# First join's table waits at use, first expert's weights in four places, last join's weights loaded in the recurrence

**Profiler page.** One profiled execution on the slowest core, in us unless ns is written; L12 is line 12 of the kernel. 1 busy time (PEld: TensorE's weight loads), 2 busy tenths in 40 slices (PEclk: granted clock), 3 DMA queues, 4 the chain that ended last, 5 costly groups with the idle time before them and its releaser, 6 DMA issues. The chain is left out here.

```text
span 3408.1 us, 46565 instructions; the slowest of 8 cores (3363.4 to 3408.1 us)
## 1 busy us (share of the span) xinstructions
PE 2567.3 (75%) x14656; PEld 1109.0 (33%) x14656; DVE 1709.1 (50%) x2257; ACT 1275.7 (37%) x1826; POOL 1048.5 (31%) x695
## 2 busy tenths in 40 slices
PE   4999944789983354997796899994166825799998
PEld 2433312323221122443343444442122312344443
DVE  2344424645541124766574677875799755210011
ACT  2688833668782121111121121222623424412221
POOL 0000000133320015775585688882053420000000
PEclk8999976889996676998898999997577969899999
DMA  7210134410016773778859876214522329610011
GB/s 151 49 28 28 28 85 139 161 39 28 25 32 131 180 108 62 143 141 151 156 107 168 147 129 116 34 26 129 186 48 45 56 58 231 149 50 24 26 50 44
DMA packets 119802, 314.44 MB, mean 92 GB/s; under 512 B 56703, under 2 KB 57343, under 8 KB 108800
## 3 DMA queue, kind: packets, MB, share of 16 engines
q0 software_dynamic: 68032, 176.83, 29.7%
q1 hardware_dynamic: 51536, 134.63, 13.3%
HBM read 1189.84 MB, written 76.47 MB: 372 GB/s over the span
## 5 line engine op out<-in xcount | busy, mean ns | idle before, releaser
L1646 PE MATMUL M_ps<-B_ws,M_xT 128*128 128x512 bf16 x2496 | 585.6, 389 | 88.3 <-DVE B_ws L1711 80.4
L1711 DVE COPY B_ws<-B_ws 128x8192 bf16 (+1 forms) x304 | 527.7, 1774 | 131.4 <-DMA B_ws<-b_w,R_all 129.3
L1646 PEld LDWEIGHTS M_ps<-B_ws,M_xT 128*128 128x128 bf16 x2496 | 247.3, 100 | 406.1 <-issue 132.2
L1686 ACT ACTIVATE M_sil<-M_ps 128x512 f32<-128x512 f32 x156 | 93.2, 598 | 562.8 <-PE M_ps L1646 513.9
L1674 PE MATMUL M_pso<-B_ws,M_gT 128*128 128x512 bf16 x1248 | 299.1, 383 | 3.2 <-DVE M_yb L1738 3.1
L1563 POOL DMA_INDIRECT B_ws<-b_w,R_all x156 | 251.5, 1612 | 160.4 <-DVE B_ws L1711 117.1
L439 ACT ACTIVATE B_E<-B_S 128x1024 bf16<-128x1024 f32 (+1 forms) x320 | 273.5, 896 | 61.0 <-PE B_S L373 57.2
L439 ACT ACTIVATE A_E<-A_S 128x1024 bf16<-128x1024 f32 (+1 forms) x320 | 275.6, 896 | 55.1 <-PE A_S L373 52.0
L1570 POOL DMA_INDIRECT B_ws<-b_w,R_all x156 | 253.5, 1625 | 62.6 <-issue 45.6
L1975 PE MATMUL D_pso<-D_wo,D_inter 128*128 128x512 bf16 x1024 | 221.7, 379 | 4.1 <-ACT D_inter L1993 4.1
L2019 DVE TENSOR_TENSOR D_pso<-D_pso,D_wobias 128x1024 f32<-128x1024 f32 x16 | 19.7, 1233 | 363.4 <-PE D_pso L1975 363.4
(11 more groups left out here) (319 smaller groups left out, 3918.9 us busy)
## 6 DMA issues: line engine op xcount, KB each, us to landing
xm<-J_x SPq DMA_DIRECT2D x48, 512.0 KB, 3.5
J_x<-xm SPq DMA_DIRECT2D x32, 512.0 KB, 7.6
H_x<-xin SPq DMA_DIRECT2D x16, 512.0 KB, 4.4
A_rb<-z_rcps SPq DMA_DIRECT2D x64, 128.0 KB, 3.4
J_x<-xin SPq DMA_DIRECT2D x16, 512.0 KB, 5.1
z_r<-J_ru SPq DMA_DIRECT2D x16, 512.0 KB, 2.6
B_rb<-z_rcps SPq DMA_DIRECT2D x64, 128.0 KB, 2.9
W_r<-z_r SPq DMA_DIRECT2D x16, 512.0 KB, 8.2
```

Of the source, the lines that this page charges most:

```text
L1646: mm = t.matmul(ps[s % 2][:], xT[:, dt * 128:(dt + 1) * 128], ws[:, WSPAN + o:WSPAN + o + CH], start=(dt == 0), stop=(dt == NDT - 1))
L1686: s.activation(out=sil[:], in_=ps1[k % 2][:], func=AF.Silu).then_inc(sil_done.h, 1)
L1711: cp = v.tensor_copy(out=ws[:, WSPAN + o:WSPAN + o + n], in_=ws[:, o:o + WSPAN + n][:, bass.ds(at[m], n)])
```

**Starting point.**

| what | us |
|---|---|
| three runs | 3441.65, 3489.99, 3607.62 (median 3489.99) |
| profiled execution, own time | 3409.73 |
| profiled execution, span of the slowest core | 3408.1 |
| first matmuls: first join L722, second join L1289, experts L1646, last join L969 | 485.3, 1066.9, 1330.0, 2791.2 |
| last start of the experts' matmuls L1646 | 2329.9 |

**Task.**

```python
x = x + _layernorm(_L0_attn_ref(_layernorm(x), ...))   # 16 heads, causal
x = x + _layernorm(_L0_ffn_ref(_layernorm(x), ...))    # below
x = x + _layernorm(_L1_attn_ref(_layernorm(x), ...))   # RWKV recurrence, then @ W_o
x = x + _layernorm(_L1_ffn_ref(_layernorm(x), ...))    # top-1 of 8 LoRA experts

def _L0_ffn_ref(x, ln1_w, ln2_w, wqkv, wo, gate_w, w13, w2):
    h = _rmsnorm(x, ln1_w)
    qkv = jnp.einsum('bsh,oh->bso', h, wqkv)
    ...                                   # rotary q and k, causal attention, 16 heads on 4
    x = x + jnp.einsum('bso,ho->bsh', attn, wo)
    h = _rmsnorm(x, ln2_w).reshape(-1, HID)
    logits = jnp.einsum('th,eh->te', h, gate_w)
    ...                                   # top 2 of 8, weights normalised
    for e in range(E):
        g = jax.nn.silu(h @ w1.T) * (h @ w3.T)
        out = out + jnp.einsum('tf,hf->th', g, w2[e]) * wfull[:, e:e + 1]
    return x + out.reshape(B, S, HID)
```

**Modification.** The first join waits for the tables where they are used and issues the later weights as its tiles advance. The first expert's quarters are loaded in four places: quarter 3 late in attention B, quarter 0 beside the route's tiles, quarter 1 after the last tile, quarter 2 in the experts' stage. The last join's and the gate's weights are loaded while the recurrence ends. In the route ScalarE's copy of the turned tile now stands ahead of the norm of a later tile.

```diff
 def stage_attend(...)          # POOL
+                if late_loads:
+                    g.wait_ge(*qk_done(NU))
+                for n, dst, src, sig in late_loads:
+                    g.wait_ge(*ex_done(n))
+                    g.dma_start(out=dst, in_=src).then_inc(sig.h, 16)
...
 def stage_join_qkv(...)        # POOL
                 g.dma_start(out=wv[:], in_=W["wvT"]).then_inc(wv_ld.h, 16)
-                g.dma_start(out=wq[:], in_=W["wqT"]).then_inc(wq_ld.h, 16)
+                half = NDT * D // 2
+                for i in range(2):
+                    g.wait_ge(*x_done(i + 1))
+                    g.dma_start(out=wq[:, i * half:(i + 1) * half],
+                                in_=W["wqT"][:, i * half:(i + 1) * half]).then_inc(wq_ld.h, 16)
+                g.wait_ge(*x_done(3))
                 g.dma_start(out=wk[:], in_=W["wkT"]).then_inc(wk_ld.h, 16)
+                g.wait_ge(*x_done(4))
+                g.dma_start(out=turn[:], in_=W["turn"]).then_inc(tab_ld.h, 16)
                 g.dma_start(out=cosf[:], in_=W["cosF"]).then_inc(tab_ld.h, 16)
+                g.wait_ge(*x_done(5))
                 g.dma_start(out=sinf[:], in_=W["sinF"]).then_inc(tab_ld.h, 16)
-                g.dma_start(out=turn[:], in_=W["turn"]).then_inc(tab_ld.h, 16)
...
-                y.dma_start(out=lw[:], in_=W["ln1"]).then_inc(lw_ld.h, 16)
                 for i in range(NX):
                     y.dma_start(out=xr[i][:], ...).then_inc(x_ld[i].h, 16)
+                    if i == 0:
+                        y.dma_start(out=lw[:], in_=W["ln1"]).then_inc(lw_ld.h, 16)
...
             def _(v):
-                v.wait_ge(*lw_ld(1))
-                v.wait_ge(*tab_ld(3))
...
                     if 0 <= i < NTT:                # i = k - 3
+                        if i == 0:
+                            v.wait_ge(*lw_ld(1))
...
+                        if u == 0:                  # k = 10
+                            v.wait_ge(*tab_ld(3))
...
+def first_part(ws, Z, c, p):
+    half = W13C // 2
+    o, n = WSPAN + c * SLABC + p * half, W2C if p == 2 else half
+    src = Z["w2"][c][0:128, :] if p == 2 else Z["w13"][c][0:128, p * half:(p + 1) * half]
+    return ws[:, o:o + n], src
...
 def stage_wo_route(...)        # POOL
-                for c in range(4):
-                    o = WSPAN + c * SLABC
-                    g.dma_start(out=ws[:, o:o + W13C], in_=Z["w13"][c][0:128, :]).then_inc(ws_ld.h, 16)
-                    g.dma_start(out=ws[:, o + W13C:o + SLABC], in_=Z["w2"][c][0:128, :]).then_inc(ws_ld.h, 16)
+                for p in range(3):
+                    g.wait_ge(*r_done(3 * p + 2))
+                    part(0, p)
                 g.wait_ge(*b_st(1))
                 for q in range(NG):
+                    if q == NG - 1:
+                        g.wait_ge(*r_done(NTT))
+                        for p in range(3):
+                            part(1, p)
                     g.wait_ge(*six_done(q + 1))
...                             # ScalarE: the copy ht <- ptr of tile k - 3 moved
...                             # ahead of the square, Ln and Exp of tile k
 def stage_moe(...)             # POOL
                 rows(0)
-                g.wait_ge(*ws_ld(8))
+                for c in range(2, 3):
+                    for p in range(3):
+                        dst, src = first_part(ws, Z, c, p)
+                        g.dma_start(out=dst, in_=src).then_inc(ws_ld[c].h, 16)
                 for c in range(4):
+                    if c == 2:
+                        rows(1)
+                    g.wait_ge(*ws_ld[c](3))
                     part13(WSPAN, c, Rt.first(), w13_first[c])
                     part2(WSPAN, c, Rt.first(), w2_first[c])
-                rows(1)
...
 def stage_recur(...)           # POOL, last round but one
+                    if u == NREC - 1:
+                        g.wait_ge(*r_mm(NREC))
+                        g.dma_start(out=wo[:], in_=W["woT"]).then_inc(wo_ld.h, 16)
+                        g.dma_start(out=gate.gw[:], in_=gate.W["gateAT"]).then_inc(gate.gw_ld.h, 16)
...
 def stage_join(...)            # POOL, TensorE
-                    g.dma_start(out=wo[:], in_=w_h).then_inc(w_ld.h, 16)
-                        g.dma_start(out=gate.gw[:], in_=gate.W["gateAT"]).then_inc(gate.gw_ld.h, 16)
...
-                if gate is not None:
-                    t.wait_ge(*gate.gw_ld(1))
...
+                        if i == 0:                  # i = k - 6
+                            t.wait_ge(*gate.gw_ld(1))
...
 def build_fused_program()
                      loads=((wo[:], WB["woT"], wo_ld),),
+                     late_loads=[(n, *first_part(ws, Z, 3, p), ws_ld[3]) for p, n in enumerate((282, 300, 308))])
```

More of the change, by code:

```diff
@@ L269, in col_of, with stage_attend @@
     return max(0, kb - qc * 4) * 128
-def stage_attend(K, tag, U, wq, wk, wk_cols, qb, kb_, vals, nv, attn_o, sums, rcps, rope=None, loads=()):
+def stage_attend(K, tag, U, wq, wk, wk_cols, qb, kb_, vals, nv, attn_o, sums, rcps, rope=None, loads=(),
+                 late_loads=()):
     nc = K.nc
@@ L748, in _ @@
                         if m == 0:
-                            t.wait_ge(*wq_ld(1))
+                            t.wait_ge(*wq_ld(2))
                             t.wait_ge(*wk_ld(1))
@@ L860, in stage_join_qkv @@
             K.end(r_st[i], (NTT + 2 - i) // 3)
-        for q in (lw_ld, wv_ld, wq_ld, wk_ld):
+        for q in (lw_ld, wv_ld, wk_ld):
             K.end(q, 1)
+        K.end(wq_ld, 2)
         K.end(tab_ld, 3)
@@ L873, with __init__ @@
     COLS = NEXP + 32
-    def __init__(self, K, es, es_j, W, pri_h):
+    def __init__(self, K, es_j, W, pri_h):
         self.W, self.pri_h = W, pri_h
@@ L881, in __init__, with stage_join @@
         self.gw_ld, self.c_ld = K.gsig("gw_ld"), K.sig("gc_ld", 16)
-        self.wi = K.sb(es, "D_wi", [128, 32 * 1024], BF16)
         self.wi_ld = [K.gsig(f"wi_ld{r}") for r in range(8)]
-def stage_join(K, tag, xin, xnew, dst, src=None, w_h=None, y_sb=None, r_out=None, rms_w=None, gate=None):
+def stage_join(K, tag, xin, xnew, dst, src=None, wo=None, w_ld=None, y_sb=None, r_out=None, rms_w=None,
+               gate=None):
     nc = K.nc
@@ L895, in stage_join @@
         P, Q = Pipe(K, es, tag + "p"), Pipe(K, es, tag + "q")
-        w_ld, lw_ld = K.gsig("w_ld"), K.sig("lw_ld", 16)
+        lw_ld = K.sig("lw_ld", 16)
         x_ld = [K.sig(f"x_ld{i}", 16) for i in range(NX)]
@@ L902, in stage_join @@
         if src is not None:
-            wo = K.sb(es, tag + "_wo", [128, NDT * D], BF16)
             py = [K.ps(es, f"{tag}_py{i}", [128, D]) for i in range(2)]
@@ L933, in _ @@
                     y.dma_start(out=lw[:], in_=rms_w).then_inc(lw_ld.h, 16)
-                if gate is not None:
-                    y.dma_start(out=gate.gb[:], in_=gate.W["gate_b"]).then_inc(gate.c_ld.h, 16)
-                    y.dma_start(out=gate.pri[:], in_=gate.pri_h).then_inc(gate.c_ld.h, 16)
                 for i in range(NX):
@@ L1082, in stage_join @@
             K.end(gate.c_ld, 2)
-        K.end(w_ld, 1 if src is not None else 0)
+        if src is not None:
+            K.end(w_ld, 1)
         K.end(lw_ld, 1 if r_out is not None else 0)
@@ L1235, in _, with part @@
                 g.dma_start(out=tri[:], in_=Z["tris"]).then_inc(t_ld.h, 16)
-                for c in range(4):
-                    o = WSPAN + c * SLABC
-                    g.dma_start(out=ws[:, o:o + W13C], in_=Z["w13"][c][0:128, :]).then_inc(ws_ld.h, 16)
-                    g.dma_start(out=ws[:, o + W13C:o + SLABC], in_=Z["w2"][c][0:128, :]).then_inc(ws_ld.h, 16)
+                def part(c, p):
+                    dst, src = first_part(ws, Z, c, p)
[3 more added lines that the diff above has]
+                    part(0, p)
                 g.wait_ge(*b_st(1))
                 for q in range(NG):
+                    if q == NG - 1:
+                        g.wait_ge(*r_done(NTT))
+                        for p in range(3):
+                            part(1, p)
                     g.wait_ge(*six_done(q + 1))
@@ L1463, in _ @@
                 for k in range(NTT + 6):
+                    i = k - 3
+                    if 0 <= i < NTT:
+                        s.wait_ge(*tr_done(i + 1))
+                        if i >= 2:
+                            s.wait_ge(*lg_done(i - 1))
+                        s.activation(out=ht[i % 2][:], in_=ptr[i % 2][:],
+                                     func=AF.Identity).then_inc(out_done.h, 1)
                     if k < NTT:
@@ L1476, in _ @@
                                      scale=-0.5).then_inc(rr_done.h, 1)
[L1477 to L1483, removed]
                     i = k - 5
@@ L1888, in stage_ffn @@
         m1, key = K.sb(es, "D_m1", [128, NTT], F32), K.sb(es, "D_key", [128, NTT], F32)
-        at = K.at["D_inter"]
-        assert at + 6144 <= K.at["D_xf"] and K.at["D_pri"] + 512 <= at + 2 * NF * CH
+        at = K.at["D_inter"] + 8192
```

(34 more changed lines are left out.)

**Forecast.** Transfers, not TensorE, bound the three places changed: 34 + 7 + 42 + 14 = 97 us, less 20 to 25 given back, about 75 of 3490 us net; predicted 3405 us, range 3340 to 3475.

**Effect.** The kernel now needs 3.0% less time.

The changed kernel takes 3325.18 us (median of 4 runs, 3320.26 to 3614.37) beside 3465.82 us for the kernel before (median of 4, 3416.64 to 3607.62). The ratio is 0.9702, with a 95% interval of 0.9627 to 0.9777: 3.0% faster. (On some executions one die ran at a lower clock; the ratios leave them out.) The profiled execution took 3327.56 us, span 3326.0 us.

What follows compares the result with a forecast made beforehand.

Steps and rivals of the forecast that it cites:

- The first join: First join, third tile: TensorE stands 37.5 us for VectorE's table wait, next tile 3.3; waiting at use gains 34 us.
- The second join's loads: Second join: VectorE's 54.3 us wait for a 512 KB tile beside four expert quarters falls to 12.1, gaining 42 us.
- the 12.1 us of the next tile: Second join: VectorE's idle time at the following tile, taken as the wait without the four quarters' transfers.
- The small table: Second join's start: first matmul, held by this table, comes 10 us after the first POOL transfer; about 7 us goes.
- The quarter loaded late in attention B: Attention: the quarter of the first expert loaded there should cost nearly nothing.
- The give-back: Quarters beside route tiles, ahead of slot-table scatters and in the experts' first block cost 20 to 25 us together.
- The forecast's 20 us a quarter: First expert's weights: each of four quarters takes about 20 us, an estimate from the tile held 81 us.
- its 81 us: Second join: the four quarters held a tile until 1141.9, 81 us after their issue.
- The last join: Weights issued at 2774.5, first matmul at 2791.2; loading them in the recurrence's tail leaves some 3 us, gaining 14.

**Why the prediction was right, and which step of it missed.**

**The second join is the main cause, the first and the last join the rest.** The change brought 3.0% (ratio 0.9702, interval 0.9627 to 0.9777), about 100 us of some 3,410. The stretches, as medians of the eight cores and taken from a second profile of the changed kernel, add up to that: the second join's output projection gained 91 us (208.5 to 117.3), by two causes, the weights' loads spread out and ScalarE's new order; the first join gained 35 us (211.1 to 176.3), the way to the last join 17 us (458.3 to 441.0); the stretches behind the second join gave back 26 + 14 us. The sum with the small ones is 98 us.

**The first join was right.** Forecast: VectorE's wait for tables that it uses nine tiles later is all on the path, 34 us. Measured: 35 us in the stage. With that join alone put back in the changed kernel, its stretch grew by 32 us and the last feed-forward started 34 us later.

**The second join's loads were right in kind, and too small.** Forecast: the stop of 54.3 us behind 24 MB of weights shrinks to the 12.1 us of the next tile, 42 us. With the loads spread and ScalarE's old order kept, the output projection took 152.7 instead of 208.5 us: 56 us. The prediction took the 12.1 us as a wait without weights. They were a second stop behind the same weights: the last transfer was issued at 1061.5 and landed 92.6 us later, at 1154.1, and the wait ended at 1156.4. In a steady tile of the kernel before VectorE waits 7.6 us, and for TensorE's matmul; against that the two stops are 46.7 + 4.5 = 51 us. Kernel before, the weights' issues and their times from issue to landing:

```profile
L1239 POOL DMA_DIRECT2D B_ws<-b_w x4: 557/580/602, 1058.3 to 1061.5; - x4
...
DMA to landing us min/median/max: 32.9/63.6/92.6
```

The Trainium skill, "DMA: Bandwidth & Descriptors", section "Queues, rings and completion order", says that each DMA engine takes turns between the queues it has work for, packet by packet. The trace agrees: a tile's load issued on SyncE's queue at 1110.2 landed after 31.3 us, at 1141.5, slowed but ahead of the weights that POOL's queue had been given at 1061.5; the 512 KB transfers of these tiles took from 4.1 to 51.5 us to land in the kernel before.

**The step that missed: the sum had no term for ScalarE's order.** The diff moved ScalarE's copy of the turned tile ahead of the square of a later tile, and the prediction gave it no price. It is worth 35 us of the output projection in the changed kernel (152.7 us with that order put back, 117.3 without) and 40 us in the kernel before (208.5 to 168.5), where the move alone brought the time to 0.9911 (0.9882 to 0.9941). The reason was in the trace of the kernel before: TensorE waited 117.6 us in all for that copy, 57.3 us of it in the one stop behind the weights and 60.3 us in twelve other waits, and each steady tile took 10.0 us although TensorE worked only 5.3 us of it on the projection. A copy of a tile turned long ago stood behind a square that needs the newest tile's sum, so that TensorE's next tile waited for a round through VectorE and ScalarE. With the copy ahead, tiles came 4.2 us apart where they were at hand; 1.7 us of that gain are the matmuls themselves, 5.30 us a tile at a granted clock of 0.83 before and 3.61 us at 1.00 after.

**The small table holds the first matmul in both kernels.** Forecast: the first matmul of the second join waits for a small table that stands with the weights, 7 us to be had. Measured: it still waits for that table, with no weights around it, and comes 8.5 us after the stage's first POOL transfer, before 10.2 us. The weights had cost it 2 us, not 7. The quarter loaded late in attention B was forecast to cost nearly nothing; the stretch that ends at this matmul takes 368.8 us instead of 365.2, about 4 us more, and in each of six profiles with that quarter it is 368.8 to 379.0 where the two without it have 364.0 and 365.2. With the first join as before it was 371.4, so the first join does not cause it; the quarter alone was not tried.

**The give-back was undersized: 20 to 25 us forecast, 40 us measured.** The stretch from the last output projection to the first slot tile grew from 56 to 82 us and the one from there to the first expert matmul from 2 to 16 us. Two quarters are 29 us of it: with both moved behind the first rows the two stretches shrank by that, while the experts' matmuls took 35 us longer. The prediction had let half of each displaced quarter be hidden, in a first block where it read the DMA engines as busy for nine tenths; from 1330 to 1360 they were busy for 0.61, and still only 9 of the two quarters' 38 us were hidden, as POOL waits for a quarter to land before it gathers (issued at 1222.8, the gather let go at 1242.0, 19 us). The forecast's 20 us a quarter is close to that, though its 81 us ended before the fourth quarter had landed. The other 11 us stay with both quarters gone. Some 8 of them lie before the last scatter of the slot table, which goes out 42 us after the last projection instead of 34: the projection got faster, the routing work behind it did not. What sets its pace was not tried.

With one quarter moved behind the last scatters, the first stretch stayed at 85 us, though the wait for the scatters fell from 22.5 to 6.6 us: DRAIN, the instruction with which POOL closes the stage and which holds all engines, grew from 3.3 to 23.9 us, as the quarter had to land first. A quarter is 6.3 MB in float32, in 19 us some 330 GB/s. The Trainium skill, "DMA: Bandwidth & Descriptors", section "Specifications", states about 358 GB/s as one core's limit to HBM; an estimate by that page is 35 us for the two quarters. The trace agrees with it: the experts' matmuls took 35 us longer with both among them.

**The last join was nearly right.** Forecast 14 us; its weights no longer hold the first matmul, and the stretch up to it is 17 us shorter in every run with the change (440.5 to 441.8 us beside 458.3 and 458.5), of which the join itself loses 1 to 5 us. No run had this part alone, and the change also takes two small loads of SyncE out of this stretch. What makes the join longer was not tried.

**The sum.** 34 + 42 + 7 + 14 less 20 to 25 gave 75 us. The order adds 35 us, the loads 14, the first join 1 and the last 3; the table's 7 us and attention B's 4 go off, the give-back takes 18 more and the last join's own stretch 5; the experts' matmuls are 4 us shorter. That is the 98 us of the stretches. The errors partly cancelled, and that is luck: the term left out was as large as the first join's. The forecast of 3405 us was reckoned from 3490, the middle of three runs that spread from 3442 to 3608; 75 us less is 3415, and no term gives the other 10. The measured median, 3325 us, lies 15 us below the range of 3340 to 3475, while the ratio of 0.9702 on 3490 is 3386, inside it.

**What to carry to other kernels.**

When a diff reorders instructions within one engine, look up who waits for the moved one: twelve waits of TensorE for one copy, 60 us in all, and a round of 10.0 us around 5.3 us of matmul priced the line that looked like tidying. A total of waits can hold a stop that has another cause, here 57.3 of 117.6 us, so look at the longest wait too. Work that depends on an old tile goes ahead of work that depends on the newest one. Before a wait is taken as the normal one, look whether the load that is blamed has landed: here it had not. A large load moved away from a stop is only gained where its new place has its own slack: ahead of small dependent gathers 6 MB cost 14 to 16 us, at their use 18, and at the end of a stage the whole time until they had landed.

**What the hardware showed that was not expected.**

POOL's DRAIN at the end of a stage waits for the loads that POOL has issued, though no instruction of the stage waits for them: 3.3 us with nothing under way, 18.5 to 32.3 us with 6.3 MB issued just before, and on all eight cores it ended 1.7 us after the last of them had landed.

A quarter alone takes less time than one of four: of the 24 MB issued in one go the last landed at 1154.1, 96 us after the first issue at 1057.8 (24 us a quarter, with the tiles' own transfers among them), and single quarters in the experts' stage landed 18.5 and 18.6 us after their issue. On the slowest core of the first profile quarter 1, issued among the scatters of the slot table, held POOL's next gather for 47 us, on the slowest core of the second profile for 31 us; in the median of the cores the stretch grew by only 26 us. Whether the mix of small scatters with large rows or the neighbouring cores make that spread was not tried.
